# Convolution by pairs of channels on half the rows each, and a last stage with high and low parts side by side

## The chip, the cores and the metric

One Trainium2 chip; the program runs on 8 cores, each with its own 16 of the 128 batch entries and no exchange between them. The time is the device time of the slowest core, in microseconds (us). Engines: PE is TensorE's matmul, PEld its weight load, DVE is VectorE, ACT is ScalarE, POOL is GpSimd, SP is SyncE, whose queue issues most DMAs.

## What is computed

x is (128, 64, 1024): batch, channel, time. Four residual layers follow one another:

```python
mask = arange(L) < length[:, None]
u_m = u * mask[:, None, :]
K = 2.0 * einsum('hn,hnl->hl', Cs, exp(P)).real        # one kernel of 1024 taps per channel
y = causal convolution of u_m with K, over 2 * L by FFT, cut to L
x = x + (y + u_m * D[:, None]) * mask[:, None, :]
x = x + einsum('bnr,bor->bno', einsum('bni,bri->bnr', x, B1[id1]), A1[id1])    # rank 16, over time
x = x + einsum('bnr,bor->bno', einsum('bni,bri->bnr', x, B2[id2]), A2[id2])
x = x + einsum('bct,bcd->bdt', x, W[id3]) + bias[id3]^T                         # 64 x 64 over channels
```

The output is float32. The kernel works with pairs of float16 values, a high part and the low remainder, and adds the three products that matter.

## The kernel before

**Kernel tables.** The taps of each channel are built as products of two short factor tables: VectorE (`turns`, `tables`), ScalarE (`trig`, `decay`) and GpSimd (`angles`, `decay_arguments`, `weigh`) prepare them in four groups of channels (`GROUPS`: 8, 16, 20, 20), TensorE multiplies them (`kernel_products`), ScalarE and VectorE split the result into high and low (`high_k`, `low_k`) and `store_k` writes it to DRAM rows (`k_rows`), interleaved high and low.

**Convolution.** It is a matrix product with a Toeplitz table. For each channel h, SP's `load_toeplitz` reads the DRAM row so that each partition starts one tap later (272 KB, 64 partitions, 1088 taps of high and low). A DMA fills only half of the 128 partitions, the upper half for odd h (`upper`); VectorE's `copy_rows` (L687) makes the other half from it, shifted by 64 taps. The table ring has `TS` = 10 slots. TensorE's `convolve` (L841) then does 24 matmuls: 8 blocks d of 128 lags times three terms (high table x high x, high table x low x, low table x high x), with moving widths 128 - 16 d. Four channels share one of three PSUM banks (`CONV_BANKS`). For each chunk of four channels VectorE adds under the mask (`keep`, L707), ScalarE takes the high part (L480), VectorE the low part (L712). The reversed x (`x_back`) is split by `high_x` on ScalarE and `low_x` on GpSimd (L351); `load_x` and `load_x_back` are DMAs on GpSimd's queue.

**Adapter tables.** They are gathered by index, turned by TensorE in fp32 (`turn_b` L852, `turn_a` L860), split, and joined (`join` L873). These jobs stand between convolutions at the channels in `TURN_B`, `TURN_A`, `JOIN`. `high_a` and `low_a` (L728) split the A tables in place.

**Last stage.** For each of 8 pairs p of batch entries TensorE does, in this written order: the product of z with the third layer's matrix (`ps_q`, L921), turning the next pair back to channels by time (`turn_back`, L897, 16 matmuls), the mix (`ps_m`, L925), the next pair's down product (`down`, L909, 24 matmuls 64 wide), and ten matmuls 512 wide (L939, L943, L944). ScalarE copies q, keeps the turned high part and qh, and writes the lower half of the output; VectorE makes the low parts, scales z, and adds the bias to the upper half (L807). SP stores each pair's output.

Every engine runs its own program in order and waits on semaphores. VectorE's order around the convolution is written out by chunk n: one copy, keep(n), three copies, the low part of chunk n - 1, then adapter and kernel-table work.

Of the kernel before, what the change touches and what calls it, by code (L numbers as in the profile page):

```python
# [13 lines left out]
P = 128  # L14
# [3 lines left out]
H = 64  # L18
# [21 lines left out]
TS = 10  # L40
HALF = P // 2
TW = L + HALF
K_AT = (None, None, 1, 3)
K_AFTER = (None, None, 5, 13)
XHS = 3
CONV_BANKS = 3
# [12 lines left out]
           ("lag0", TC), ("eye2", H), ("z_scale", 4 * R), ("mix", 4 * R), ("ident", P), ("ident_b", P), ("ident_a", P))  # L59
# [11 lines left out]
def upper(h):  # L71
    return h % 2


def shape_constants():
# [15 lines left out]
    cols = np.arange(4 * R)  # L91
    own = (p[:, None] // H) == (cols // (2 * R))
    c[:, COL["z_scale"]] = own * np.where(cols // R % 2 == 0, 1 / A_SCALE**2, 1 / A_SCALE)
# [3 lines left out]
    c[cols, COL["mix"].start + cols] = 1.0  # L97
# [6 lines left out]
SPLIT_A = (3, 4, 5, 6, 9, 11, 12, 13)  # L104
GATHER_B, GATHER_A = (5, 7), (6, 8)
K_TABLES = (None, None, 0, 2)
IW_AT = 8


def beside(jobs, n):  # L110

    return [k for k, h in enumerate(jobs) if h // BANK_CH == n]
# [6 lines left out]
def storage(nc, ctx):  # L119
# [26 lines left out]
    m.x_back = sb("x_back", [P, XBS, XC, JB], F32)  # L146
    m.xt = sb("xt", [P, XS * XC // BANK_CH, JB, BANK_CH], F32)
    m.xh = sb("xh", [P, XHS, XC, JB], F16)
    m.xl = sb("xl", [P, XHS, XC, JB], F16)
    m.toep = sb("toep", [P, TS, TW, 2], F16)  # L150
    m.x1h = sb("x1h", [P, J, B, H], F16)
    m.x1l = sb("x1l", [P, J, B, H], F16)
# [5 lines left out]
    m.bth, m.btl = (sb(f"bt{part}", [P, J, B, 2 * R], F16) for part in "hl")  # L158
    m.a_hl = sb("a_hl", [P, PAIRS, L], F16)
    m.mix = sb("mix", [4 * R, PAIRS, 2, 4 * R], F32)  # L160
    m.wn = sb("wn", [P, PAIRS, H + 1], F32)
    m.iw = sb("iw", [P, PAIRS, P], F32)
    m.iwh = sb("iwh", [P, PAIRS, P], F16)
    m.iwl = sb("iwl", [P, PAIRS, P], F16)

    m.zf = sb("zf", [P, 4 * R], F32)
    m.qf = sb("qf", [4 * R, P], F32)
    m.qh = sb("qh", [P, P], F16)
    m.ql = sb("ql", [P, 2, P], F16)

    m.outt = m.toep[:, 0:2, :, :].rearrange("p s t a -> p s (t a)")[:, :, 0:2 * L].bitcast(F32)
    halves = m.toep[:, 2:4, :, :].rearrange("p s t a -> p s (t a)")
    m.xnh, m.xnl = halves[:, :, 0:L], halves[:, :, L:2 * L]
# [19 lines left out]
def program(nc, x, x_back, par, d_skip, consts, ids, b_tab, a_tab, w_tab, out):  # L193
    V, S, PE, GP = nc.vector, nc.scalar, nc.tensor, nc.gpsimd
    with ExitStack() as ctx:
# [3 lines left out]
        def sem(name):  # L199
# [17 lines left out]
        table_copied = sem("table_copied")  # L217
# [4 lines left out]
        w_gathered, iw_cleared, identity_added, iw_high, iw_ready = (  # L222
            sem(n) for n in ("w_gathered", "iw_cleared", "identity_added", "iw_high", "iw_ready"))
# [6 lines left out]
        ql_cleared = sem("ql_cleared")  # L230
# [6 lines left out]
        def conv_bank(n):  # L237
            return ps[:, n % CONV_BANKS, :]

# [13 lines left out]
        def turned(p):  # L253

            return ps[:, 2 * (p % 2):2 * (p % 2) + 2, :].rearrange("p s n -> p (s n)")
# [739 lines left out]
```

## Time and profile before

| | us |
|---|---|
| median of three runs (225.02 to 226.13) | 226.05 |
| the profiled execution | 225.69 |
| its span on the slowest core, core 6 | 223.9 |
| span of the other cores | 221.1 to 223.8 |
| mean granted TensorE clock, core 6 | 0.873 of 2.4 GHz |
| busy: PE, DVE, ACT, POOL | 134.8, 169.0, 70.7, 72.1 |

The span is counted from the first to the last instruction of a core; the execution's own time has 1.8 us around it. Stages on core 6: parameters and first kernel tables to 41.9 us, convolution to 176.3, last stage to 223.9. TensorE's busy time counts overlapping records once and their ends are modelled, so rates are read from the distance of starts. Details are in the rows further on.

### The profile page before, as it was taken

Reading aid. Unit: us, or ns where it says so; the run is one execution under the profiler, and the core shown is the slowest. Engines: PE = TensorE matmul, PEld = TensorE weight load, DVE = VectorE, ACT = ScalarE, POOL = GpSimd, SP = SyncE. Lnnn points to the kernel's source line nnn. Section 1 sums busy time; section 2 is a strip of 40 time slices with the busy share of each in tenths; the row PEclk is TensorE's granted clock in tenths of the full one; section 3 lists DMA queues with packets and bytes.
Section 4 is the critical chain, followed back from the end, with each engine's and each line's share of the span. In section 5 each row is a group of like instructions: output and inputs, shape, how many; then the busy total and the mean of one; then the engine's idle time right before and its main releaser. Section 6 shows DMA issues by size and latency. Waiting matters only on the chain.

```text
span 223.9 us, 5425 instructions; the slowest of 8 cores (221.1 to 223.9 us)
## 1 busy us (share of the span) xinstructions
PE 134.8 (60%) x2352; PEld 117.3 (52%) x2352; DVE 169.0 (75%) x275; ACT 70.7 (32%) x106; POOL 72.1 (32%) x65
## 2 busy tenths in 40 slices
PE   0000100631486519948694996857967399999982
PEld 0000000631486519948694996747966386556640
DVE  1899796999939993999499799699899824554441
ACT  2135053006401831254322224213331134334441
POOL 1578794665681096050063053080000000000000
PEclk9999999995558555996999599997999859999998
DMA  4996149725798635999999999997530001222233
GB/s 106 247 341 154 40 163 217 179 32 149 204 259 205 161 100 121 264 236 236 227 191 273 276 188 257 228 235 177 161 95 3 0 3 74 113 97 94 98 136 145
DMA packets 14010, 36.31 MB, mean 162 GB/s; under 512 B 5346, under 2 KB 5538, under 8 KB 13986
## 3 DMA queue, kind: packets, MB, share of 16 engines
q1 hardware_dynamic: 8850, 25.49, 44.6%
q0 software_dynamic: 2992, 10.23, 16.7%
q10 hardware_dynamic: 2144, 0.25, 0.9%
q8 instruction: 18, 0.29, 0.6%
q14 instruction: 6, 0.05, 0.1%
HBM read 31.47 MB, written 4.49 MB: 161 GB/s over the span
## 4 chain that ended last, share of the span: by engine, by line
DVE 51%; PE 30%; issue 8%; ACT 4%; POOL 2%; DMA 1%; ACTq 1%; SPq 0%; DVEq 0%
DVE toep L687 16%; PE ps L841 8%; DVE a_hl L728 5%; PE ps L939 5%; DVE xt L707 4%; PE ps L897 4%; PE ps L860 3%; PE ps L909 3%; DVE x1l L712 3%; DVE k_rounded L627 3%; DVE k_cu L650 2%; PE ps L944 2%; PE ps L925 2%; PE ps L943 2%; DVE work L574 1%
## 5 line engine op out<-in xcount | busy, mean ns | idle before, releaser
L841 PE MATMUL ps<-xh,toep 128*128 128x128 f16 (+7 forms) x1024 | 72.7, 211 | 28.0 <-DVE toep L687 25.2
L841 PEld LDWEIGHTS ps<-xh,toep 128*128 128x128 f16 x1024 | 68.3, 108 | 29.9 <-issue 15.2
L841 PE MATMUL ps<-xl,toep 128*128 128x128 f16 (+7 forms) x512 | 69.5, 211 | 0.1
L687 DVE COPY toep<-toep 64x2048 f16<-64x2048 f16 x64 | 52.5, 820 | 1.9
L841 PEld LDWEIGHTS ps<-xl,toep 128*128 128x128 f16 x512 | 51.8, 108 | 0.2 <-issue 0.2
L819 PE MATMUL ps<-k_v,k_u 128*32 128x32 f32 x128 | 2.6, 243 | 49.2 <-DVE k_v L656 49.2
L819 PEld LDWEIGHTS ps<-k_v,k_u 128*32 128x32 f32 x128 | 2.1, 153 | 49.4 <-issue 26.9
L480 ACT ACTIVATE x1h<-xt 128x512 f16<-128x512 f32 x16 | 10.0, 628 | 42.3 <-DVE xt L707 42.2
L707 DVE COPY_PREDICATED xt<-mask,ps 128x512 f32<-128x512 uint8 x16 | 11.8, 738 | 14.4 <-PE ps L841 14.1
L351 POOL TENSOR_TENSOR xl<-x_back,xh 128x1024 f16<-128x1024 f32 x8 | 17.2, 2145 | 1.2 <-ACT xh L432 1.1
L370 POOL DMA_DIRECT2D xt<-in_x x5 | 3.0, 608 | 42.0 <-DVE x1l L712 42.0
L728 DVE SCALAR_TENSOR_TENSOR a_hl<-work,a_hl 64x1024 f16<-64x1024 f32 x8 | 14.5, 1818 | 0.2
L712 DVE TENSOR_TENSOR x1l<-xt,x1h 128x512 f16<-128x512 f32 x16 | 12.0, 751 | 0.6
L800 DVE TENSOR_TENSOR ql<-ps,qh 64x128 f16<-64x128 f32 x8 | 2.3, 289 | 13.4 <-ACT qh L538 13.4
L786 DVE TENSOR_TENSOR toep<-ps,toep 128x1024 f16<-128x1024 f32 x8 | 9.7, 1215 | 2.6 <-ACT toep L527 2.5
L542 ACT ACTIVATE toep<-ps,wn 128x512 f32<-128x512 f32 x8 | 5.5, 687 | 17.4 <-PE ps L944 17.4
L527 ACT ACTIVATE toep<-ps 128x1024 f16<-128x1024 f32 x8 | 8.2, 1023 | 8.4 <-PE ps L897 8.4
L860 PE MATMUL ps<-const,work 128*128 128x64 f32 x64 | 9.2, 304 | 2.4 <-DVE btl L717 2.4
L432 ACT ACTIVATE xh<-x_back 128x1024 f16<-128x1024 f32 x8 | 8.4, 1046 | 7.2 <-DMA x_back<-in_x_back 6.1
L807 DVE TENSOR_SCALAR toep<-ps,wn 128x512 f32<-128x512 f32 x8 | 6.0, 750 | 5.6 <-PE ps L944 5.6
L860 PEld LDWEIGHTS ps<-const,work 128*128 128x128 f32 x64 | 8.7, 219 | 2.6 <-issue 2.6
L346 POOL TENSOR_TENSOR k_su<-k_su,par 128x640 f32<-128x640 f32 (+1 forms) x3 | 4.3, 1438 | 17.7 <-ACT k_cu L437 17.7
(134 smaller groups left out, 313.6 us busy)
## 6 DMA issues: line engine op xcount, KB each, us to landing
toep<-k_rows SPq DMA_DIRECT2D x64, 272.0 KB, 6.9
out<-toep SPq DMA_DIRECT2D x8, 512.0 KB, 2.7
x_back<-in_x_back POOLq DMA_DIRECT2D x6, 512.0 KB, 9.5
xt<-in_x POOLq DMA_DIRECT2D x5, 512.0 KB, 8.2
xt<-in_x SPq DMA_DIRECT2D x3, 512.0 KB, 9.7
x_back<-in_x_back SPq DMA_DIRECT2D x2, 512.0 KB, 6.8
const<-in_consts SPq DMA_DIRECT2D x1, 288.0 KB
mix<-in_consts SPq DMA_DIRECT2D x1, 256.0 KB
```

Source lines behind the costliest of these rows:

```text
L351: GP.tensor_tensor(m.xl[:, n % XHS, :, :], m.x_back[:, n % XBS, :, :], m.xh[:, n % XHS, :, :], ALU.subtract).then_inc(xl_ready, 1)
L432: S.activation(m.xh[:, n % XHS, :, :], m.x_back[:, n % XBS, :, :], ACT.Copy).then_inc(xh_ready, 1)
L480: S.activation(by_time(m.x1h, n), x_chunk(n), ACT.Copy).then_inc(x1h_ready, 1)
L687: V.tensor_copy(to, of).then_inc(table_copied, 1)
L707: V.copy_predicated(x_chunk(n), m.mask[:].rearrange("p j b h -> p (j b) h"), conv_bank(n).rearrange("p (h t) -> p t h", h=BANK_CH)).then_i ...
L712: V.tensor_tensor(by_time(m.x1l, n), x_chunk(n), by_time(m.x1h, n), ALU.subtract).then_inc(x1l_ready, 1)
L728: V.scalar_tensor_tensor(m.a_hl[others, p, :], m.a_s[rows, p // 2 % 2, :], A_SCALE, m.a_hl[rows, p, :], ALU.mult, ALU.subtract).then_inc(a ...
L786: V.tensor_tensor(m.xnl[:, p % 2, :], turned(p), m.xnh[:, p % 2, :], ALU.subtract).then_inc(xnl_ready, 1)
L841: last = PE.matmul(to[:, d * B:JB], m.toep[:, h % TS, cols, part], xs[:, slot, h % XC, 0:JB - d * B], start=(d == 0 and part == 0 and xs i ...
L860: last = PE.matmul(turned_a[:, j, :, :], m.a_s[:, k % 2, j * P:(j + 1) * P], const(m, "ident_a").rearrange("p (b l r) -> p b l r", b=4, l= ...
L897: last = PE.matmul(turned(p)[:, j * P:(j + 1) * P], xs[:, j, 2 * p:2 * p + 2, :].rearrange("p b h -> p (b h)"), m.ident[:], start=start, s ...
L939: PE.matmul(ps[:, 4 + half, :], w[:, p, :], xs[:, p % 2, cut], start=(i == 0), stop=False)
```

## The change

The convolution goes by pairs of channels. `channels(q)` gives channel `low` and `low + 4`; one table lies in partitions 0 to 63 and the other in 64 to 127 of the same slot, each loaded by its own DMA as before. `copy_rows` and its semaphore are gone. Each side is multiplied on its own 64 rows, in 16 blocks of 64 lags, and the two sides write different PSUM banks. x is laid out on the host so that a partition holds both 64-lag halves of its side's channel. The ring has 8 slots of two channels, there are four convolution banks (0, 1, 2, 7), and the orders of VectorE, ScalarE and GpSimd now go by groups of eight channels:

```diff
-TS = 10
+TS = 8
-CONV_BANKS = 3
+CONV_BANKS = (0, 1, 2, 7)
+def channels(q):
+    low = q // BANK_CH * XC + q % BANK_CH
+    return low, low + BANK_CH
...
-                    base = HALF if upper(h) else 0
-                    for d in range(J):
-                        cols = slice(base + P * d, base + P * (d + 1))
+                    pe.wait_ge(toep_loaded[q % TS], 32 * (q // TS + 1))
+                    for d in range(LAGS):
+                        first = d // 2
+                        cols = slice(HALF * d, HALF * d + P)
+                        of = slice((1 - d % 2) * JB, (2 - d % 2) * JB - first * B)
                         for part, xs in ((0, m.xh), (0, m.xl), (1, m.xh)):
-                            last = PE.matmul(to[:, d * B:JB], m.toep[:, h % TS, cols, part], xs[:, slot, h % XC, 0:JB - d * B],
+                            for side in range(2):
+                                rows = slice(HALF * side, HALF * (side + 1))
+                                to = conv_bank(2 * group + side)[:, i * JB + first * B:(i + 1) * JB]
+                                last = PE.matmul(to, m.toep[rows, q % TS, cols, part], xs[rows, slot, i, of],
...
                 tables(1)
-                for h in range(0, BANK_CH):
-                    copy_rows(h)
                 low_k(1)
-                make_mask()
                 turns(2)
-                for n in range(CHUNKS):
+                make_mask()
+                tables(2)
+                for n in range(XCHUNKS):
+                    for h in of_group(n):
+                        for jobs, do in ((TURN_B, low_b), (TURN_A, low_at), (JOIN, keep_mix)):
+                            if h in jobs:
+                                do(jobs.index(h))
+                    keep(2 * n)
+                    keep(2 * n + 1)
+                    if n < 2:
+                        low_k(n + 2)
+                    low_x1(2 * n)
+                    low_x1(2 * n + 1)
+                    if n == 0:
+                        turns(3)
+                        tables(3)
```

kernel_products(2) and (3) now stand behind pairs 3 and 7 in TensorE's order (behind channels 5 and 13 before).

In the last stage the high and low parts of x after the first layer lie side by side (`m.x1`), and those of the B tables (`m.bt`). The turned matrix of one batch entry then has 64 rows of high and 64 of low parts, and the down product takes all four combinations in 16 matmuls. Scaling and the zeroing of foreign blocks move from z to q (`q_scale`, on VectorE; q was copied by ScalarE). q's product for the next pair is issued behind the output's matmuls. The output's matmuls are split by batch entry and by rows:

```diff
+                    for b in range(2):
+                        for j in range(J):
+                            last = PE.matmul(turned(b)[:, j * P:(j + 1) * P], m.x1[:, j, 2 * p + b, :, :].rearrange("p s h -> p (s h)"),
+                                             m.ident[:], start=True, stop=True)
...
                     for half in range(2):
-                        for i, (w, xs) in enumerate(((m.iwh, m.xnh), (m.iwh, m.xnl), (m.iwl, m.xnh))):
-                            PE.matmul(ps[:, 4 + half, :], w[:, p, :], xs[:, p % 2, cut], start=(i == 0), stop=False)
+                        for b in range(2):
+                            PE.matmul(ps[own[b], 4 + half, :], m.iwh[:, 2 * p + b, :], m.xn[:, p % 2, b, cuts[half]],
+                                      start=True, stop=False, skip_group_check=True)
                     pe.wait_ge(ql_ready, p + 1)
+                    def low_terms(half, stop):
+                        for b in range(2):
+                            PE.matmul(ps[own[b], 4 + half, :], m.iwl[:, 2 * p + b, :], m.xn[0:H, p % 2, b, cuts[half]],
+                                      start=False, stop=stop, skip_group_check=True)
+                            last = PE.matmul(ps[own[b], 5 - half, :], m.ql[HALF:P, own[b]], m.a_hl[HALF:P, p, cuts[1 - half]],
+                                             start=False, stop=stop, skip_group_check=True)
+                        return last
+                    low_terms(0, False).then_inc(first_lows_added, 1)
                     for half in range(2):
-                        PE.matmul(ps[:, 4 + half, :], m.qh[:], m.a_hl[:, p, cut], start=False, stop=False)
-                        last = PE.matmul(ps[:, 4 + half, :], m.ql[:, p % 2, :], m.a_hl[:, p, cut], start=False, stop=True)
+                        PE.matmul(ps[:, 4 + half, :], m.qh[:], m.a_hl[:, p, cuts[half]], start=False, stop=False, skip_group_check=True)
+                    pe.wait_ge(first_lows_added, p + 1)
+                    last = low_terms(1, True)
                     last.then_inc(mixed_done, 1)
+                    if p + 1 < PAIRS:
+                        mix_q(p + 1)
```

Both turned halves are now kept as they are: entry 0 by ScalarE, entry 1 by VectorE (`keep_first`, `keep_second`), where ScalarE took the high part and VectorE subtracted before.

## Rows read from the trace of the kernel before

**Rows 1.** Page, part 1: engine, busy us (share of span), instructions

```profile
PE 134.8 (60%) x2352; PEld 117.3 (52%) x2352; DVE 169.0 (75%) x275; ACT 70.7 (32%) x106; POOL 72.1 (32%) x65
```

**Rows 2.** Busy us (instructions) of PE, PEld, DVE, ACT, POOL by stretch; PE clock, DMA share, GB/s

```profile
41.90:63.50 21.60, 9.21 (x196) 8.64 (x192) 20.78 (x27) 6.71 (x9) 14.15 (x11) 0.71 0.58 138
60.00:70.00 10.00, 6.40 (x138) 6.12 (x138) 6.43 (x8) 0.87 (x2) 6.24 (x6) 0.59 1.03 256
63.50:90.00 26.50, 17.11 (x329) 16.57 (x322) 19.27 (x25) 8.03 (x12) 13.96 (x13) 0.59 0.65 164
90.00:165.00 75.00, 58.35 (x1131) 56.95 (x1128) 65.25 (x87) 23.62 (x29) 18.84 (x15) 0.91 0.94 226
63.50:176.30 112.80, 83.52 (x1672) 81.35 (x1664) 95.35 (x128) 33.96 (x44) 32.80 (x28) 0.84 0.78 189
187.60:216.00 28.40, 28.40 (x325) 17.81 (x325) 14.09 (x24) 12.21 (x24) 0.00 (x0) 1.00 0.28 112
```

**Rows 3.** Groups by line: engine, operation, shapes, count, busy us, mean ns

```profile
L687 DVE COPY toep<-toep 64x2048 f16<-64x2048 f16 x64 | 52.5, 820 | 1.9
...
L860 PE MATMUL ps<-const,work 128*128 128x64 f32 x64 | 9.2, 304 | 2.4 <-DVE btl L717 2.4
...
L852 PE MATMUL ps<-const,b_s 128*128 128x128 f32 x64 | 8.1, 280 | 1.1 <-DVE atl L722 1.0
```

**Rows 4.** Who waited for whom: us in total, times, longest

```profile
PE ps L841 <- DVE toep L687: 25.2, 16, 7.4
...
SPq L310 <- PE ps L841: 75.3, 48, 6.1
```

**Rows 5.** Timeline, PE: start, length, line, shape, at 1.2 GHz (first) and 2.4

```profile
63.59 0.31 PE L841 MATMUL ps<-xl,toep 128*128 128x128 f16 x1
...
65.07 0.31 PE L841 MATMUL ps<-xl,toep 128*128 128x128 f16 x1
...
129.96 0.22 PE L841 MATMUL ps<-xl,toep 128*128 128x128 f16 x1
...
130.71 0.17 PE L841 MATMUL ps<-xl,toep 128*128 128x16 f16 x1
...
130.82 0.22 PE L841 MATMUL ps<-xl,toep 128*128 128x128 f16 x1
```

**Rows 6.** Instructions of L819 at 62.6 us: shortest, median, longest ns, starts

```profile
L819 PE MATMUL ps<-k_v,k_u x40: 241/241/263, 62.6 to 63.1; 128*32 128x32 f32 x40
```

**Rows 7.** Timeline, DVE: start, length, line, shapes

```profile
28.42 5.33 DVE L627 TENSOR_SCALAR k_rounded<-k_tu 128x512 f32<-128x512 f32 x1
...
46.78 0.32 DVE L660 TENSOR_TENSOR khl<-ps,khl 128x128 f16<-128x128 f32 x1
...
49.10 0.49 DVE L627 TENSOR_SCALAR k_rounded<-k_tu 128x640 f32<-128x640 f32 x1
...
176.35 0.73 DVE L707 COPY_PREDICATED xt<-mask,ps 128x512 f32<-128x512 uint8 x1
```

**Rows 8.** Timeline, POOL, from 41 us

```profile
41.10 1.76 POOL L341 TENSOR_TENSOR k_tu<-par,const 128x640 f32<-128x640 f32 x1 [2.13 <-DVE k_v L656]
```

**Rows 9.** Page, part 6: DMA issues, count, KB each, median us to landing

```profile
toep<-k_rows SPq DMA_DIRECT2D x64, 272.0 KB, 6.9
```

**Rows 10.** The chain that ended last, one pair of the last stage

```profile
187.60 0.36 PE ps L921 x2
187.96 1.00 PE ps L897 x16
188.96 0.42 PE ps L925 x2
189.38 0.81 PE ps L909 x24
190.18 1.29 PE ps L939 x6
191.48 0.22 PE ps L943
```

More of the change, by code:

```diff
@@ L66, with first_pair @@
 NIDS = B + QUADS + PAIRS
-def upper(h):
-    return h % 2
+def channels(q):
+    low = q // BANK_CH * XC + q % BANK_CH
+    return low, low + BANK_CH
+def first_pair(g):
+    return min(q for q in range(H // 2) if max(channels(q)) >= GROUPS[g][0])
 def shape_constants():
@@ L96, in shape_constants, with of_group @@
     c[p, COL["ident_a"].start + p] = A_SCALE
-    c[cols, COL["mix"].start + cols] = 1.0
+    c[p, COL["mix"].start + p // H * 2 * R + p % (2 * R)] = 1.0
     return c
 TURN_B, TURN_A, JOIN = (19, 31, 39, 46), (26, 34, 42, 51), (32, 41, 48, 56)
[L104 to L112, printed above, removed]
+SPLIT_A = (1, 1, 2, 2, 4, 4, 5, 6)
+GATHER_B, GATHER_A = (2, 3), (3, 4)
+K_AFTER = (None, None, 3, 7)
+IW_AT = 3
+def of_group(n):
+    return range(n * XC, (n + 1) * XC)
 class Core:
@@ L157, in storage @@
     m.ath, m.atl = (sb(f"at{part}", [P, J, 4, 2 * R], F16) for part in "hl")
-    m.bth, m.btl = (sb(f"bt{part}", [P, J, B, 2 * R], F16) for part in "hl")
+    m.bt = sb("bt", [P, J, B, 2, 2 * R], F16)
+    m.bth, m.btl = m.bt[:, :, :, 0, :], m.bt[:, :, :, 1, :]
     m.a_hl = sb("a_hl", [P, PAIRS, L], F16)
-    m.mix = sb("mix", [4 * R, PAIRS, 2, 4 * R], F32)
+    m.mix = sb("mix", [P, PAIRS, 2, 4 * R], F32)
     m.wn = sb("wn", [P, PAIRS, H + 1], F32)
[L162 to L167, printed above, removed]
+    m.iw = sb("iw", [P, B, H], F32)
+    m.iwh = sb("iwh", [P, B, H], F16)
+    m.iwl = sb("iwl", [H, B, H], F16)
+    m.zf = sb("zf", [P, P], F32)
+    m.qf = sb("qf", [P, P], F32)
     m.qh = sb("qh", [P, P], F16)
-    m.ql = sb("ql", [P, 2, P], F16)
+    m.ql = sb("ql", [P, P], F16)
     m.outt = m.toep[:, 0:2, :, :].rearrange("p s t a -> p s (t a)")[:, :, 0:2 * L].bitcast(F32)
-    halves = m.toep[:, 2:4, :, :].rearrange("p s t a -> p s (t a)")
-    m.xnh, m.xnl = halves[:, :, 0:L], halves[:, :, L:2 * L]
+    m.xn = m.toep[:, 2:4, :, :].rearrange("p s t a -> p s (t a)")[:, :, 0:2 * L].rearrange("p s (b t) -> p s b t", b=2)
     m.ps = ctx.enter_context(nc.psum_tensor("ps", [P, 8, 512], F32))
@@ L747, in _ @@
                 tables(1)
[L748 to L749 removed]
                 low_k(1)
+                turns(2)
                 make_mask()
[L752 to L776 removed]
@@ L892, in turn_back @@
                         pe.wait_ge(ident_ready, 1)
[L893 to L898 removed]
+                    else:
+                        pe.wait_ge(xn0_ready, p)
+                        pe.wait_ge(xn1_ready, p)
+                    for b in range(2):
+                        for j in range(J):
+                            last = PE.matmul(turned(b)[:, j * P:(j + 1) * P], m.x1[:, j, 2 * p + b, :, :].rearrange("p s h -> p (s h)"),
+                                             m.ident[:], start=True, stop=True)
                     last.then_inc(turned_back, 1)
```

316 lines of the change are left out of this document (143 added, 173 removed).

## The prediction, made before the changed kernel was run

> **What bounds the kernel now.** I read the busy shares first, then the busy time by stretch, then who waits for whom, then single instructions. The shares name VectorE (DVE), 75% busy, ahead of TensorE (PE) at 60% [rows 1]. The stretches show where that matters [rows 2]: from 90 to 165 us VectorE is busy 65.25 of 75 us, and the DMA engines show a share of 0.94 at 226 GB/s, so two resources are nearly full and TensorE, 58.35 of 75 us by records that overlap, is not. From 187.6 to 216 TensorE is busy all 28.40 us and VectorE half of it. The kernel therefore has two regimes: a convolution (41.9 to 176.3 us) that is fed by VectorE and DMA, and a last stage (to 223.9 us) that is pure TensorE.
>
> The largest VectorE group is L687, the copy of each channel's table from one half of the partitions to the other: 64 x 820 ns = 52.5 us [rows 3]. TensorE's waits name it too: 25.2 us of the convolution's idle time end on it [rows 4]. SP's table queue waited 75.3 us for slots that a convolution had to free [rows 4], so DMA was paced by the consumers and not only by its own rate.
>
> **The change, part by part.**
>
> (a) *The copies.* 52.5 us of VectorE work go, of which about 51.6 lie in the convolution. VectorE keeps some 80 us of work over that stage, so it stops being a bound. What is late next is TensorE or DMA.
>
> (b) *TensorE's convolution.* Before, a channel is 24 weight loads and matmuls over 128 rows. Now a pair of channels is 96 over 64 rows: 16 lags x 3 terms x 2 sides. The moving widths still run from 128 down to 16, each used twice. The trace prices a channel at 0.86 us at granted 2.4 GHz (129.96 to 130.82) and 1.48 us at 1.2 GHz (63.59 to 65.07) [rows 5]. The narrow end shows a floor: from the last xl matmul, 16 wide, to the next channel's first xl there are three starts in 0.11 us (130.71 to 130.82), one of them 128 wide at 55 ns, so 27 ns for each of the 16-wide ones with their weight loads [rows 5]. If the two sides take turns, a pair costs 4 x 0.86 = 3.44 us (5.9 at 1.2 GHz), against 2 x 0.86 = 1.72 before. If they overlap, a step of two costs the larger of its width and two floors. With the floor of 27 ns a step is 54 ns at every width: 48 x 54 = 2.6 us. The only matmuls before on a part of the array are L819's, on 32-column parts: 40 records start within 0.5 us, 13 ns each [rows 6], though 32 columns in one pass take 27 ns at 1.2 GHz, the clock granted there. Parts of the array do overlap then, and the floor is lower: two of 13 ns make 26, the width sets nearly every step (6 steps each of 55, 48, 41, 35, 28 ns and 18 of 26), and a pair is 1.7 us. L819 splits columns, not rows, so it is near evidence, not the same thing. I take 2.4 us, between 1.7 and 2.6 and nearer the row with the same weight width; 3.44 stays as the other end.
>
> The Trainium skill says the same of the split ("TensorEngine Tiling (Array Packing)", Key Properties): different tiles load weights and multiply in parallel; its Gotcha 1 asks that row tiles write different PSUM banks, which the change does with four convolution banks. By that rule a pair would cost 1.7 to 2.6 us; no row of before shows a row split.
>
> (c) *The start.* Kernel tables of the second group are no longer stored behind four copies: low_k(1) stood at 46.78 us [rows 7], behind the first four copies, and now comes at about 42.5, so the second group's tables load from about 46.5 us. The gain goes no further at once. turns(2) now begins at about 43, while GpSimd works on its four products from 41.10 on (1.7 us each, to 47.9) [rows 8]. With GpSimd so busy, the same rounding operation took 5.33 us at 28.42, against 0.49 us at 49.10 with GpSimd idle [rows 7]. I cost this as a stall to 47.9: turns(2) to 52.5, tables(2) to 58, where they ended at 62.6. In VectorE's new order turns(3) follows the keeps of the first eight channels and meets GpSimd's next products in the same way: tables(3) at about 77.5 us. TensorE does eight pairs by then and waits for them, since kernel_products(3) stands after pair 7 in its order: it goes on at 78.3.
>
> (d) *The rest of TensorE's convolution stage.* 24 pairs x 2.4 = 57.6 us; the turns of the adapter tables stay, 8.1 + 9.2 us [rows 3]; the four joins, 24 matmuls each like L909's 0.81 us, are 3.2. That is 78.3 + 57.6 + 20.5 = 156.4 us.
>
> (e) *DMA.* From 46.5 us there are 56 tables of 0.2785 MB (272 KB each [rows 9]), 15.6 MB, and 7.8 MB of x, reversed x and gathers (15 pieces of 0.52 MB). 226 GB/s at a share of 0.94 [rows 2] makes 240 at full share: 23.4 MB / 240 GB/s = 97.5 us, so 144 us; the last table takes 6.9 us to land [rows 9] and its pair 2.4: 153 us. Each table is still one DMA over 64 partitions, and ring slots grow from 10 channels to 16, so the feed itself is not dearer. At 256 GB/s, which a full share gave from 60 to 70 us [rows 2], it would be 147. The two limits lie 3 us apart; where both are close each sometimes makes the other wait, and I take 158 for the end, against 176.3.
>
> (f) *The last stage.* Before, a pair of sequences is 0.36 + 1.00 + 0.42 + 0.81 + 1.29 + 4 x 0.215 = 4.74 us on TensorE [rows 10]. After: q's product 0.42 (128 weight columns as in L925); the down product 16 matmuls instead of 24, 0.54; the mix 0.42; turning back still 16, 1.00; then 14 matmuls 512 wide, twelve of them on a half or a quarter of the array. Four (iwh) are two column halves, eight (iwl, ql) are four quarters, two (qh) are whole. If all overlap they are 2 + 2 + 2 passes of 0.215 = 1.29; if none, 3.01. Changes of shape cost about 0.1 us between L897 and L925 now; I add 0.15. That is 3.8 us, or 5.5 with no overlap. The other engines have room: VectorE works 14.09 us over the six pairs of the stretch to 216, 2.35 each, and gains the scaling of q and a z twice as wide, some 0.4; ScalarE works 12.21, 2.0 each, and loses q's copy [rows 2]. q's scaling (on VectorE now, 0.28) lies beside the next down product (0.54), which is its cover; gone, it would add 0.4 per pair. Saving 8 x 0.94 = 7.5; at the seam 0.8 is lost, since the last eight channels now end together and VectorE has two keeps and two subtractions behind them instead of one of each (0.73 at 176.35 [rows 7]). From the last convolution to the end: 223.9 - 176.3 = 47.6 before, 41 after.
>
> The sum: 158 + 41 = 199 us of span; the profiled execution took 225.69 with a span of 223.9, so 1.8 lies outside: **201 us**. That execution is 0.36 below the median of 226.05.
>
> **The rivals.**
>
> *The halves take turns (slower).* Place: the matmuls of the two sides in the convolution. Price: a pair is 3.44 us warm; the end is 78.3 + 20.5 + 24p, and with the last stage's row quarters in turn too (8 passes instead of 6, +3.4) the time is 145 + 24p. From p = 3.4 us it is no longer faster than before: warm it gives 227, and with the first eight pairs at 1.2 GHz (granted 0.59 from 63.5 to 90 [rows 2]), 8 x 2.5 / 2 = 10 us more: 237. I name 233. Against: the 13 ns of L819. For: those are column parts with separate output partitions, while row parts share output partitions.
>
> *The feed binds lower.* If tables come only at the 189 GB/s that the whole stretch averaged [rows 2], 23.4 MB take 124 us: 170.5 + 9 + 41 + 1.8 = 222; half way between that and the 240, 212. For: the share was already 0.94. Against: SP waited 75.3 us for slots. Beside it stands the Trainium skill ("SBUF — State Buffer", The DMA port swizzle): 64 partitions reach half of the ports, 196 GB/s at 1 MiB, and two transfers to both halves together gain 6%. By that the estimate is 15.6 MB / 196 GB/s = 80 us for tables, and with 7.8 MB at 240 GB/s, 112 us: 211. The trace with 226 GB/s over a mix of both kinds neither proves nor excludes it.
>
> *The last stage gains nothing.* Shape changes or quarters in turn: 4.7 per pair and the convolution as forecast: 208.
>
> *Better.* Pair 1.7 us, so that TensorE would be done by 140, and 256 GB/s: the feed ends the convolution at 147, 190 in all.
>
> **How the numbers follow.** Forecast 0.58 (192 to 210), lower feed 0.13 (212), last stage 0.05 (208), better 0.10 (190), turns 0.14 (233). The range 188 to 217 leaves out the turns and the extremes of the feed and of the fast case. A difference under 0.5% is about what a measurement of this kernel can't tell from none. Faster is everything but the turns: 0.86; of these, warm turns give no change, 0.03, and the rest is slower, 0.11.
>
> **What would show it.** Starts of the two sides' matmuls in the profile after: 25 ns or less apart with a pair at 1.7 to 2.6 us confirms the overlap; 3.4 us refutes it. Two sides at 27 ns each throughout mean that the floor is per instruction. TensorE's waits should fall on the tables' DMA (feed) or on the kernel tables before pair 8 (start); table latencies above 10 us with a DMA share near 1 after 78 us say feed. VectorE's busy time should fall from 169 to about 118 us. L841's successor should end at about 158 us, and the last stage repeat every 3.8 us. Wrong would be: a pair above 3.4 us, or feeding waits of tens of us.

## The result: slower, 232.05 us, and the profile after

The changed kernel took 232.05 us, the median of four runs (231.04 to 234.34), beside 226.09 us for the kernel before in the same comparison; the ratio is 1.029 (1.019 to 1.038). It is slower, by 1.9 to 3.8%. The ratios in this text leave out slow executions, mostly ones in which the cores of one die ran over 1% longer at a lower granted clock; the medians hold them. The profiled execution took 231.75 us with a span of 230.0. The forecast was 201.0.

The first row gives the busy shares, as [rows 1] does for the kernel before. The second gives the fetches of the instruction queue (times, MB, share of the DMA engines). The third says of which engines the chain that ended last is made.

```profile
PE 137.3 (60%) x3856; PEld 120.6 (52%) x3856; DVE 120.5 (52%) x237; ACT 76.1 (33%) x102; POOL 67.8 (30%) x63
...
q8 instruction: 30, 0.49, 1.0%
...
PE 55%; DVE 19%; issue 19%; POOL 2%; DMA 1%; ACT 1%; SPq 0%; DVEq 0%
```

VectorE fell from 169.0 to 120.5 us, as it should, and nothing took its place: no engine is above 60%. What is new is the third row. "Issue" is time in which an engine waited for nothing that the profile shows. In the kernel before it was 8% of the chain, and here it is 19%. TensorE's waits (us in total, times, longest) say where:

```profile
PE ps L808 <- DVE k_v L655: 44.4, 3, 27.1
PE ps L834 <- issue: 37.3, 18, 5.9
PE ps L904 <- DVE x L704: 2.8, 1, 2.8
PE ps L808 <- issue: 2.4, 1, 2.4
PE ps L866 <- issue: 0.7, 1, 0.7
```

The 25.2 us of waiting for copies [rows 4] are gone, no wait for a table's DMA is there, and the convolution's matmuls (L834) stood 37.3 us for no visible reason. The same view of the kernel before has 2.7 us of such waits:

```profile
PE ps L841 <- issue: 2.7, 3, 1.3
```

The stretches, in the columns of [rows 2]:

```profile
41.90:63.50 21.60, 13.53 (x548) 12.92 (x546) 15.22 (x22) 7.82 (x11) 16.46 (x14) 0.84 0.76 170
63.50:90.00 26.50, 11.80 (x429) 11.30 (x431) 11.69 (x17) 10.44 (x13) 8.70 (x9) 0.67 0.96 219
90.00:165.00 75.00, 58.31 (x1716) 55.75 (x1712) 26.76 (x46) 21.30 (x25) 17.71 (x14) 0.80 0.79 197
165.00:188.80 23.80, 19.03 (x722) 18.18 (x717) 11.17 (x27) 6.28 (x8) 0.00 (x0) 0.86 0.02 5
188.80:230.00 41.20, 33.38 (x400) 21.30 (x400) 24.49 (x44) 17.18 (x26) 0.00 (x0) 0.96 0.26 103
```

From 165 us on all tables are there (a DMA share of 0.02) and VectorE is half idle, and the convolution still needs 23.8 us. It ends at 188.8 us instead of 176.3. The last stage then takes 41.2 us, where it took 47.6. So 12.5 us were lost before the last stage and 6.4 gained in it.

TensorE's timeline inside one pair of channels shows both what worked and what did not (start, length, line, shapes, idle before):

```profile
47.00 0.22 PE L834 MATMUL ps<-xl,toep 64*128 64x128 f16 x2
47.05 0.27 PE L834 MATMUL ps<-xh,toep 64*128 64x128 f16 x4
...
48.54 0.17 PE L834 MATMUL ps<-xl,toep 64*128 64x16 f16 x2
48.57 0.19 PE L834 MATMUL ps<-xh,toep 64*128 64x16 f16 x3
49.96 0.18 PE L834 MATMUL ps<-xh,toep 64*128 64x16 f16 x1 [1.20 <-issue]
...
50.08 0.24 PE L834 MATMUL ps<-xl,toep 64*128 64x128 f16 x2
```

The two sides start together (x2, x4), and from 47.00 to 48.6 nearly a whole pair goes through. Then, of the last lag's first term, the one side ran in the group at 48.57 and the other came alone, 1.2 us later. Nothing is waited for in the code between the two sides of one lag. The chain (start, length, what) shows how the stops are spaced; TensorE's records count matmuls, and each has a weight load beside it, so x128 is 256 instructions:

```profile
72.03 3.35 issue
75.38 3.93 PE ps L834 x128
79.31 1.44 issue
...
83.20 5.86 issue
89.06 3.68 PE ps L834 x119
92.75 3.33 issue
...
104.79 1.66 issue
106.45 2.37 PE ps L834 x128
108.82 3.83 issue
...
162.64 1.82 PE ps L834 x96
```

The last row is a pair without a stop: 96 matmuls, two channels, 1.8 us. In many places TensorE works 128 matmuls and stops, works 128 and stops. Not every block ends in a stop: between 167.85 and 179.59 us, where slow turns of adapter tables lie between the pairs, three blocks (382 matmuls) went through in 11.7 us without one. A fetch of the code queue carries 0.49 MB / 30 = 16 KB, and the page's instructions agree with the count: 2 x 3856 / 30 = 257 for each fetch; before, 2 x 2352 / 18 = 261. The theory from here on is that **TensorE runs out of code**: a block of 256 matmuls and loads is worked off in 2.4 us at granted 2.4 GHz (106.45), and the next block isn't there yet. With nothing else on the DMA queues the fetches can be seen one by one; this is the DMA view of 176 to 186 us, in 40 slices of 0.25 us:

```profile
GB/s 0 0 0 0 0 0 0 66 0 0 0 0 0 0 0 0 0 0 0 0 0 66 0 0 0 0 0 0 0 0 0 0 0 0 0 0 66 0 0 0
...
q8 instruction: 3, 0.05, 2.3%
```

The chain's stops in the same stretch are these:

```profile
179.59 0.65 issue
...
183.14 0.83 issue
...
186.54 1.43 issue
```

The fetches start 14 and 15 slices, some 3.6 us, apart. Between two stops lie 2.6 to 2.9 us of work, and the stops last 0.7 to 1.4. Each stop ends (180.25, 183.97, 187.98) some 2.5 to 3 us after a fetch has started, and the next fetch starts 1 us after each of the first two ends. While tables fill the queues the stops are longer, up to 5.9 us.

The Trainium skill ("Runtime: NRT & Kernel Launch", Instruction fetch mechanics) describes the same blocks, 16 KiB or 256 instructions, fetched by the sequencer's own DMA queue while the current block runs, and calls the cost "mostly hidden". By that rule there would be next to no waits here. The block size agrees with this trace, and so does the rule for the kernel before (2.7 us in all); for this kernel the 37.3 us decide against it.

### The profile page after: what moved, and what is told of

Same layout as the page of the kernel before. It is cut to its first block, busy times and chain, and to the rows that moved or that the text cites. A ratio compares the mean times of both kernels' runs of the same rounds, so it can differ in the third digit from the quotient of the medians.

```text
span 230.0 us, 8395 instructions; the slowest of 8 cores (221.4 to 230.0 us)
## 1 busy us (share of the span) xinstructions
PE 137.3 (60%) x3856; PEld 120.6 (52%) x3856; DVE 120.5 (52%) x237; ACT 76.1 (33%) x102; POOL 67.8 (30%) x63
## 4 chain that ended last, share of the span: by engine, by line
PE 55%; DVE 19%; issue 19%; POOL 2%; DMA 1%; ACT 1%; SPq 0%; DVEq 0%
PE ps L834 29%; PE ps L853 5%; PE ps L845 5%; PE ps L892 3%; DVE k_rounded L626 3%; PE ps L947 2%; PE ps L941 2%; PE ps L955 2%; PE ps L866 2%; PE ps L904 1%; DVE mask L675 1%; DVE work L573 1%; DVE k_tu L627 1%; DMA const<-in_consts 1%; PE ps L925 1%
## 5 line engine op out<-in xcount | busy, mean ns | idle before, releaser
L834 PE MATMUL ps<-xh,toep 64*128 64x128 f16 (+7 forms) x2048 | 75.0, 211 | 28.0 <-issue 28.0
L834 PEld LDWEIGHTS ps<-xh,toep 64*128 64x128 f16 x2048 | 69.0, 106 | 28.1 <-issue 27.1
L834 PE MATMUL ps<-xl,toep 64*128 64x128 f16 (+7 forms) x1024 | 72.4, 211 | 9.3 <-issue 9.3
L834 PEld LDWEIGHTS ps<-xl,toep 64*128 64x128 f16 x1024 | 54.0, 106 | 12.9 <-issue 12.9
L709 DVE TENSOR_TENSOR bt<-ps,bt 128x1024 f16<-128x1024 f32 x4 | 4.9, 1225 | 35.2 <-ACT bt L462 35.2
L353 POOL TENSOR_TENSOR xl<-x_back,xh 128x1024 f16<-128x1024 f32 x8 | 17.4, 2170 | 15.6 <-ACT xh L432 15.5
L482 ACT ACTIVATE x<-xt 128x512 f16<-128x512 f32 x16 | 9.8, 631 | 29.0 <-DVE xt L699 21.4
L704 DVE TENSOR_TENSOR x<-xt,x 128x512 f16<-128x512 f32 x16 | 11.3, 746 | 6.6 <-ACT x L482 6.1
L845 PE MATMUL ps<-const,b_s 128*128 128x128 f32 x64 | 11.3, 350 | 0.0
L771 DVE CAST toep<-ps 128x1024 f16<-128x1024 f32 x8 | 9.8, 1225 | 1.3 <-PE ps L892 1.3
L845 PEld LDWEIGHTS ps<-const,b_s 128*128 128x128 f32 x64 | 10.4, 254 | 0.1
```

Source lines behind the costliest of these rows:

```text
L353: GP.tensor_tensor(m.xl[:, n % XHS, :, :], m.x_back[:, n % XBS, :, :], m.xh[:, n % XHS, :, :], ALU.subtract).then_inc(xl_ready, 1)
L482: S.activation(by_time(m.x1h, n), x_chunk(n), ACT.Copy).then_inc(x1h_ready, 1)
L704: V.tensor_tensor(by_time(m.x1l, n), x_chunk(n), by_time(m.x1h, n), ALU.subtract).then_inc(x1l_ready, 1)
L771: V.tensor_copy(m.xn[:, p % 2, 1, :], turned(1)).then_inc(xn1_ready, 1)
L834: last = PE.matmul(to, m.toep[rows, q % TS, cols, part], xs[rows, slot, i, of], start=(d == 0 and part == 0 and xs is m.xh), stop=(d == LA ...
L845: last = PE.matmul(turned_table[:, j, :], m.b_s[:, k % 2, j * P:(j + 1) * P], const(m, "ident_b"), start=True, stop=True)
```

## Experiments

The rival to the code theory is that a stop is a hidden wait for the tables' transfers or for the clock. The table gathers all runs. Issue waits are those of TensorE after its first products, for the slowest core and as the mean over the eight cores; "end" is the end of the convolution on the slowest core, taken as the start of VectorE's last keep (176.35 us before [rows 7]). Five times are of one execution each: new convolution with old last stage, widths in two halves, two terms, quarter tables, and the first of the ring of four.

| kernel | TensorE instructions | fetches | issue waits, us (mean) | end, us | time, us |
|---|---|---|---|---|---|
| before | 4704 | 18 | 2.7 (2.9) | 176.3 | 226.09 |
| changed | 7712 | 30 | 40.4 (39.0) | 188.8 | 232.05 |
| old convolution, new last stage | 4640 | 18 | 2.0 (1.8) | 182.5 | 226.81 |
| the same, last stage's copies on ScalarE | 4640 | 18 | 5.1 (4.1) | 179.6 | 223.24 |
| new convolution, old last stage | 7776 | 30 | 43.0 (39.6) | 189.5 | 238.77 |
| before, each width in two halves | 7776 | 30 | 17.6 (15.2) | 197.4 | 246.56 |
| changed, two terms of three | 5664 | 22 | 30.4 (31.1) | 168.1 | 211.41 |
| changed, quarter tables | 7712 | 30 | 22.6 (23.6) | 164.4 | 207.91 |
| changed, ring of four | 7712 | 30 | 36.7 (34.9) | 181.6 | 225.32 |
| the same, timed again | 7712 | 30 | 35.7 (37.1) | 184.5 | 230.99 |
| one matmul for both sides | 4640 | 18 | 0.5 (0.1) | 174.8 | 217.56 |
| one matmul, earlier fourth tables | 4640 | 18 | 0.0 (0.0) | 174.3 | 216.41 |
| one matmul, earlier, ring of four | 4640 | 18 | 0.0 (0.2) | 171.8 | 213.95 |

**One half of the change at a time.** The first keeps the convolution over 128 rows with its copies and takes the new last stage; the second does the opposite. What the first adds to VectorE is this:

```diff
-                V.tensor_tensor(m.iw[half, :, H * b:H * (b + 1)], m.wn[half, :, 0:H], ...
+                for copy in range(2):
+                    V.tensor_tensor(pairs[H * copy:H * (copy + 1), :, b, :], m.wn[half, :, 0:H], ...
...
+                for row in (2 * own, 2 * own + 2 * R):
+                    V.tensor_scalar(m.mix[row:row + R, p, :, own + R:own + 2 * R], ...
```

> The convolution of before, the last stage of after. Both theories put the loss into the convolution and the gain into the last stage, so they agree here: the pair period in the last stage falls from 4.74 to about 3.95 us, TensorE's idle time without a releaser stays near the 2.7 us of before, and the time is 226.1 - 8 x 0.79 = about 220 us (218 to 222). If the last stage gave nothing, 226.

> The convolution of after, the last stage of before. If the parts add, 232 + 6 = about 238 us, with the convolution ending near 188 us of the span as in after, and with TensorE idle without a releaser for some 35 to 40 us.

The first took 226.81 us (median of ten), ratio 1.005 (1.001 to 1.009): my expectation of about 220 missed. Its last stage does gain: from the end of the convolution at 182.45 to 224.2 are 41.8 us. But its convolution ends 6 us later. VectorE, which sets that convolution's pace, was busy 176.9 us instead of 169.0; its group of mix copies has twice the count of before:

```profile
L734 DVE TENSOR_SCALAR mix<-ps 16x32 f32<-16x32 f32 x32 | 5.9, 186 | 0.9
```

The second took 238.77 us in its one execution, as expected, with the stops in full:

```profile
PE ps L830 <- issue: 37.4, 18, 5.3
PE ps L804 <- issue: 4.1, 1, 4.1
```

So the convolution alone brings the loss, and the last stage alone is worth its 6.4 us only where VectorE has room for its preparation.

**The copies of the last stage on ScalarE.** The second copies of the mix matrices and of the identity go from VectorE to ScalarE:

```diff
-                        for row in (2 * own, 2 * own + 2 * R):
-                            V.tensor_scalar(m.mix[row:row + R, ...
+                        row = 2 * own
+                        V.tensor_scalar(m.mix[row:row + R, ...
...
+                        S.activation(m.mix[row:row + R, p, :, own + R:own + 2 * R],
```

> The old convolution with the new last stage as in the first experiment, but the second copies of the mixing matrices and of the identity added to the weights are made by ScalarE instead of VectorE. If it was VectorE's extra preparation that moved the end of the old convolution from 176.3 to 182.45 us, the end moves back to 176 to 179 us and the run takes 219 to 223 us, ratio to the kernel before 0.97 to 0.985. If the last stage's form delays the convolution in another way (order, PSUM, ScalarE itself), the run stays at 225 to 228 us.

223.24 us (222.01 to 223.83), ratio 0.986 (0.981 to 0.992); the slowest core ends its convolution at 179.6 us. VectorE's work went to 172.5 us and three of the six lost microseconds came back. The direction is as expected; time, ratio and end all lie just outside the sizes that I had named. What keeps the other three isn't shown: VectorE still works 3.5 us more than before, and the issue waits are 5.1 us instead of 2.0.

**More code without a row split.** The kernel before, each matmul cut into two of half the width; same data, same copies.

```diff
-    last = PE.matmul(to[:, d * B:JB], m.toep[:, h % TS, cols, part], xs[:, slot, h % XC, 0:JB - d * B],
+    w = JB - d * B
+    for lo, hi in ((0, w // 2), (w // 2, w)):
+        last = PE.matmul(to[:, d * B + lo:d * B + hi], m.toep[:, h % TS, cols, part], xs[:, slot, h % XC, lo:hi],
```

> The kernel before, copies and all, with each convolution matmul cut into two of half the width: the same tables, the same columns, 3072 convolution matmuls instead of 1536. Code theory (TensorE waits for its own instructions, which come in blocks of 256, i.e. 128 loads and matmuls): stalls without a releaser of 1 to 5 us appear every 128 matmuls, 20 us or more in all against 2.7, some 30 blocks are fetched instead of 18, and the time rises to 240 us or more. Feed theory (the tables' DMA is late because both sides need it at once): nothing about tables changes, so the stalls do not appear, and the time stays within 226 to 232 (the 27 ns floor makes a channel 1.3 us instead of 0.86, under VectorE's pace of 1.8).

246.56 us, with these waits:

```profile
PE ps L843 <- issue: 17.6, 10, 4.8
PE ps L843 <- DVE toep L687: 13.5, 8, 7.0
```

The stops appear in the old kernel as soon as its code has 30 blocks. They are shorter than the 20 us I named as the least, since this kernel still waits for copies in between. Its 20 us of loss aren't code alone: TensorE's busy time rose from 134.8 to 157.7 us.

**Less code.** The changed kernel with two of the three terms:

```diff
-                        for part, xs in ((0, m.xh), (0, m.xl), (1, m.xh)):
+                        for part, xs in ((0, m.xh), (0, m.xl)):
```

> The kernel after without the third term (low table by high x), which leaves that part of the sum out; tables are loaded whole, so DMA traffic is unchanged, and TensorE's convolution has 4096 instructions instead of 6144. Code theory: 22 blocks instead of 30, eight waits fewer, each worth a period of 5 to 6 us less the work of 2.3: the time falls by 25 us or more, to about 200 to 207. Feed theory: the same tables at the same rate, so 228 to 232.

211.41 us, 22 fetches, 20.6 us faster than the changed kernel with every table still loaded in full. If the feed had set the pace, a third less work on TensorE would have moved little. So this run speaks against the feed, but only in part for the code: TensorE's busy time fell by 15.5 us (137.3 to 121.8) and its issue waits by 10.0 (40.4 to 30.4). The gain was expected at 25 us and more. The size is off: the waits per block stayed as they were (30.4 us for 22 blocks, 40.4 for 30), and the remaining stops of the convolution's line are longer, 27.1 us for 11 (after the join another 3.3) against 37.3 for 18.

**Less DMA, the same code.**

```diff
+                        w = TW if q < TS else TW // 4
-                                     bass.AP(m.k_rows.tensor, (h * KPAD + 1) * 2, [[2, HALF], [1, 2 * TW]])
+                                     bass.AP(m.k_rows.tensor, (h * KPAD + 1) * 2, [[2, HALF], [1, 2 * w]])
```

> The changed kernel, but from the ninth pair of channels on a table's transfer brings only the first quarter of its taps (the rest of the buffer keeps what an earlier pair left, so the sums are not the reference's). Every matmul and weight load stays, so the code is as long as before; the tables' bytes fall to a quarter. Theory (TensorE waits for its own code, and the fetch takes as long as it does because the DMA queues are full of table packets): the count of fetches stays at 30, but the distance between fetches in the convolution falls from 5 to 9 us to about the 3.6 us seen at 177 to 188 us where the DMA is idle, the issue waits of the convolution's matmul line fall from 37.3 us to 15 to 25 us, and the run takes 210 to 218 us. Rival A (code alone, the load on the DMA has no part in it): issue waits stay at 35 to 40 us, run 230 to 233 us. Rival B (the transfers of the tables are the limit and the issue waits are hidden transfer waits): issue waits nearly vanish, below 8 us, and the run takes 195 to 203 us.

207.91 us. The waits and the stretch from 90 to 165 us (columns of [rows 2]):

```profile
PE ps L835 <- issue: 20.1, 17, 4.0
```

```profile
90.00:165.00 75.00, 61.58 (x2194) 58.50 (x2186) 35.82 (x70) 25.25 (x30) 14.30 (x12) 0.91 0.34 92
```

Both parts of the theory hold. The stops remain, 17 of them, though the DMA share is 0.34 instead of 0.79, so they are not the tables (rival B). They are shorter, 20.1 / 17 = 1.2 us each against 37.3 / 18 = 2.1, so how long a fetch takes does hang on what else is on the DMA (rival A is out). The time fell by 24 us, 2 more than the range. The waits, as means over the cores, explain 39.0 - 23.6 = 15 of them. The rest goes with the clock: the granted one is 0.91 in this stretch where it was 0.80, and TensorE's busy time, for the same 3856 matmuls, is 128.6 us where it was 137.3.

**A shallower queue.** Four instead of eight slots of tables per side, in the changed kernel (`TS = 8` becomes `TS = 4`), so that fewer packets stand ahead of a fetch.

> The changed kernel with four instead of eight slots of tables per side, so at most 8 tables rather than 16 are queued ahead of a fetch. The bytes and the instructions are unchanged. Theory with the depth of the queue as what a fetch waits behind: the fetches come closer together, issue waits fall from 37.3 us to 20 to 30 us and the run takes 218 to 228 us. Theory with the share of the DMA engines as what matters, not the depth: issue waits stay within 34 to 40 us and the run at 230 to 236 us. Rival (the feed of tables binds): a shallower ring can only hurt, waits of the matmul line for the tables' DMA appear, several us of them, and the run takes 236 us or more.

> The changed kernel with the ring of four again, now timed in rounds beside the kernel before, since one look cannot tell 225 from 230 us when the changed kernel's own executions run from 231.0 to 234.3. If the depth of the tables' queue has a part in how long a fetch of code takes, the median is 223 to 228 us and the ratio to the kernel before 0.985 to 1.01, below the changed kernel's 1.019 to 1.038. If the first look was a lucky execution, 229 to 233 us.

The first execution took 225.32 us; five more had a median of 230.99 (227.67 to 236.1), ratio 1.020 (1.012 to 1.029), which overlaps the changed kernel's 1.019 to 1.038. The mean issue waits of the two profiles are 34.9 and 37.1 us against 39.0. An effect of the depth isn't shown, and a small one, of some 2 us, isn't excluded; a single execution, 5.7 us below the later median, was too little to go by. Only the amount that moves (the run before this) is shown to matter.

**Half the code for the same result.** If code is the limit, a form with fewer and larger matmuls should win even at more columns. One matmul over all 128 rows takes both channels of a pair: x is held twice, with zeros in the rows of the other side, and the outputs lie side by side in one bank. A pair is 48 matmuls of up to 256 columns instead of 96 of up to 128; there are still no table copies. The low halves of x are made by VectorE instead of GpSimd. A pair is now two neighbouring channels, and the ring has seven slots instead of eight (`TS = 7`).

```diff
-            for side in range(2):
-                rows = slice(HALF * side, HALF * (side + 1))
-                to = conv_bank(2 * group + side)[:, i * JB + first * B:(i + 1) * JB]
-                last = PE.matmul(to, m.toep[rows, q % TS, cols, part], xs[rows, slot, i, of],
+            last = PE.matmul(own[:, :, first * B:JB], m.toep[:, q % TS, cols, part], xs[:, slot, i, :, of],
...
+                    for side in range(2):
+                        S.activation(m.xh[:, n % XHS, :, side, :], m.x_back[:, n % XBS, :, :], ACT.Identity, scale=sel(side))
```

> The changed kernel, but the two sides of a pair of channels are computed by one matmul over all 128 rows instead of two over 64: the x values carry zeros in the other side's rows (VectorE and ScalarE write both copies), so a pair takes 48 matmuls of up to 256 columns instead of 96 of up to 128. The code is as short as the old kernel's, no table copies are made, and the new last stage is kept. Code theory: q8 fetches fall from 30 to 18 or 19, issue waits of the convolution's line from 37.3 us to under 8 us; the matmuls of a pair take about 3.0 us warm (twice the columns of the old kernel's channel), 24 pairs x 3.0 = 72 us against 24 x 1.7 = 41 us of work and 40 us of waits in the changed kernel; with the full DMA feed (153 us to the end of the tables) and the last stage of 41 us the run takes 208 to 220 us, most likely 214, faster than both kernels. Rival (the tables' feed or the low clock is what kept TensorE waiting, not code): 228 to 236 us, with waits on the tables' DMA or with matmuls at double length filling what the issue waits were.

217.56 us, ratio 0.964 (0.959 to 0.969), faster than both kernels and within the 208 to 220 us expected. TensorE's waits, and parts of the chain:

```profile
PE ps L837 <- issue: 0.5, 1, 0.5
```

```profile
113.84 3.05 PE ps L837 x48
116.89 0.71 PE ps L869 x24
117.60 3.05 PE ps L837 x48
```

A pair costs 3.05 us, against 1.8 in the changed kernel, and yet its convolution ends at 174.8 us instead of 188.8. The tables are the same bytes and the DMA share is as high (0.99 between 100 and 120 us), so neither the feed nor the copies' absence explains it. 256 instructions now take 256 / 96 x 3.05 = 8.1 us, and the fetches hide. That the ring has one slot less isn't the reason: even four slots less brought no effect that is shown. TensorE was granted 0.97 of its clock from 81.4 to 174.8 us, where the changed kernel had 0.81 from 81.2 to 188.8.

**A better start for it.** That kernel begins its long run of pairs at 81.4 us only, since GpSimd waited 12.5 us for a slot of x ahead of the fourth tables' arguments. Two operations change places:

```diff
-                load_x_back(4)
                 angles(3)
                 decay_arguments(3)
                 weigh(3)
+                load_x_back(4)
```

(and on VectorE the low half of the third group goes between `turns(3)` and `tables(3)`).

> The one-matmul kernel of the run before, with two things moved in the start only: on GpSimd the load of the fifth group of x (which waited 12.5 us for VectorE's low half and held back the arguments of the fourth set of kernel tables) goes behind the weighing of that set, and on VectorE the low half of the third group goes between the two steps of that set. No instruction is added or taken away. If the convolution of that kernel is now TensorE's own work (93.4 us from 81.4 to 174.8, of it 0.5 us of issue waits), the whole of it moves with its start: the fourth set's products start at 72 to 75 us instead of 80.4, the convolution ends at 166 to 170 us and the run takes 208 to 213 us. Rival: the feed of tables (DMA share 0.99 and 0.96 between 100 and 140 us) binds close behind; then waits of the matmul line for the tables' DMA or a transfer appear and the run stays at 214 to 218 us.

The products of the fourth set came at 75.1 us, 5.3 earlier, and most cores' spans were 208 to 209 us. But the time is 216.41 (ratio 0.957, 0.951 to 0.963), above the 208 to 213 that I expected: in each execution one or two cores took 212 to 215, and the slowest counts. In the profiled one, cores 0 and 5 ended their convolution at 167.2 and 166.9 us, as expected, and core 2, the slowest, at 174.3. Its chain has this:

```profile
116.39 1.05 POOL b_s L355
117.75 15.55 DMA work<-in_a_tab,idx
133.34 2.96 PE ps L857 x16
```

A gather took 15.6 us to land. TensorE stood only 2.0 us for it; what followed cost more. These are core 2's wait and its stretches right after it (columns of [rows 2]):

```profile
PE ps L857 <- DMA work<-in_a_tab,idx: 2.0, 1, 2.0
```

```profile
134.00:137.00 3.00, 3.00 (x17) 2.75 (x17) 1.49 (x2) 2.93 (x4) 0.00 (x0) 0.53 1.05 246
137.00:140.00 3.00, 3.00 (x20) 2.61 (x19) 2.75 (x10) 2.22 (x3) 0.00 (x0) 0.50 1.04 266
```

The granted clock was 0.53 and 0.50 there, and 1.00 in the same stretches on core 0, which had no such wait. Six microseconds at half the clock cost about 3 more. The other late core, core 6 (212.6 us), had the same pair of events: a wait of 1.9 us and a granted clock of 0.53 from 134 to 137. I took the depth of the tables' queue for the cause and set `TS = 4`:

> The one-matmul kernel with the earlier fourth set, with four slots of tables per side instead of seven. In the kernel with seven slots most cores took 208 to 209 us, but in each execution one or two took 212 to 215: in its profile a gather of table a took 15.6 us to land at 117.8 us, while the median of such gathers was 10.4 us there and 5.9 us in the changed kernel with a ring of four. Theory (short transfers of GpSimd's queue queue behind the tables that are waiting): the gathers land in 5 to 8 us, no core falls behind by more than 3 us, and the run takes 209 to 213 us. Rival (the late gather has nothing to do with the depth of the tables' queue): gathers stay above 9 us, the slowest core at 213 to 216 us span and the run at 215 to 218 us. Against both: if four slots are too few to keep TensorE fed at 3.05 us per pair, its line waits for the tables' DMA and all cores get longer.

213.95 us, ratio 0.944 (0.937 to 0.950), the fastest of all, just above the 209 to 213 expected. The reason is not shown to be mine: gathers still took 9.1 us in the median where I expected 5 to 8, and in the slowest core's chain the late one is now a table:

```profile
128.77 15.00 DMA toep<-k_rows
```

Such late tables, of 13.3 to 15.3 us, stand in the chains of six of the eight cores, so lateness didn't go away. What went away is its aftermath: TensorE's waits for tables were 0.3 to 2.3 us on these six cores, none at a stretch longer than 1.4, and the granted clock stayed at 1.00 from 130 to 168 us on all eight. Why single transfers take 15 us, with the DMA engines nearly full, stays open, and so does whether the ring is what made the waits shorter.

## Why the prediction was wrong

**(a) Copies.** Right. VectorE's 52.5 us went, and its busy time is 120.5 where about 118 was forecast.

**(b) TensorE's pair.** The overlap was right, and better than taken: 1.8 us where I had 2.4 between 1.7 and 2.6. That is near my bound of 1.7, with the floor of 13 ns from L819. The Trainium skill ("TensorEngine Tiling (Array Packing)", Key Properties) states that different tiles load weights and multiply in parallel. The trace agrees, with 96 matmuls in 1.82 us at 162.64. The rival in which the sides take turns is out.

**(d) The step that failed.** It makes up the rest of TensorE's convolution from matmul times alone, 24 x 2.4 + 20.5 us, and so puts the supply of instructions at nothing; the runs showed 27.3 us of stops there. I priced the pair by its matmuls' widths and their floor, and never asked whether so many instructions arrive in time. The counts were in step (b): 24 weight loads and matmuls per channel of before, 96 per pair of now, so 96 instructions per pair become 192 in the same time. The convolution has 3072 matmuls instead of 1536, the whole program 30 blocks instead of 18. I listed as possible bounds VectorE, TensorE's array and DMA; TensorE's supply of code wasn't one of them, in the sum or among the rivals. In the kernel before, the issue waits were 2.7 us and looked like nothing. The signs I had named for being wrong, a pair above 3.4 us or tens of microseconds of waits for the feed, both stayed away.

**The size.** The stretch from the fourth set's products on can be compared with (d), by TensorE's waits and busy time in it:

```profile
PE ps L834 <- issue: 26.6, 14, 5.9
PE ps L866 <- issue: 0.7, 1, 0.7
```

```profile
81.20:188.80 107.60, 80.28 (x2576) 76.70 (x2576) 41.72 (x77) 32.13 (x38) 18.25 (x15) 0.81 0.64 156
```

I had a start at 78.3, 78.1 us of work and 1.6 for two limits that lie close: 158. It was a start at 81.2, 80.3 us of work and 27.3 us of stops: 188.8. So 27.3 of the 30.8 us are the stops themselves. The work came out as forecast by luck: at 1.8 us per pair it would have been 43.2 + 20.5 = 64 us, and the low clock (0.81 granted over this stretch, and 64 / 0.81 = 79; 128 matmuls took 3.93 us at 75.38 and 2.37 at 106.45) put some 16 on it, about what the oversized 2.4 had put there.

**(c) Start.** Near: tables(2) ended at 55.7 instead of 58, since the rounding at 42.75 took 1.37 us and not 5.33. The fourth set's products came at 81.2 instead of 78.3, and not for the reason forecast: its tables were done at 74.0, 3.5 us earlier than I had said, and TensorE, after 9.5 us of stops within its first eight pairs (4.69, 3.35 and 1.44 in the chain), wasn't there yet. The term was nearly right by luck.

**(e) Feed.** Not reached. TensorE waited for no table, a table landed in 6.8 us where it was 6.9 [rows 9], and the rival of a lower feed is out. The feed's own limit, 153 us in the forecast, stays untested: the kernels without the stops end at 171.8 to 174.8 us on their slowest cores, with TensorE busy nearly throughout, and the most that TensorE waited for tables in any of them is 2.3 us.

**(f) Last stage.** Near: two successive turns of x (L892) in the chain are 3.96 us apart where I said 3.8 and it was 4.74 [rows 10]; the stage took 41.2 us where I said 41.

```profile
195.95 0.89 PE ps L892 x16
...
199.91 0.89 PE ps L892 x16
```

What I costed at nothing there, the preparation of the second copies on VectorE, was free only because the copies of tables had gone. With the old convolution the end came 6 us later; three of these came back when the copies moved to ScalarE.

**The chances.** Slower had 0.11, all of it on the turns. The outcome came by a mechanism with no share at all, 15 us above the range.

## What to carry to other kernels

Count instructions as well as busy time. Where TensorE's stream of small matmuls and loads works off 256 instructions faster than the next 256 come, it stands at most blocks, and a split that doubles the instructions at the same array time can lose. Here fetches came 3.6 us apart with the DMA idle, and 5.4 to 8.3 us lay between the ends of the long stops while tables loaded; at 8.1 us per block there was next to no wait. The signs are issue waits between instructions that wait for nothing, at equal counts of 256, and a rising count of instruction fetches. Fewer, wider matmuls won here although each pair took 3.05 us on the array instead of 1.8.

## What the runs showed of the hardware

- Code for TensorE comes in blocks of 256 instructions (16 KB a fetch). With the DMA idle and 2.6 to 2.9 us of work per block, TensorE stood 0.7 to 1.4 us at a stop; a stop of the convolution's line took 1.2 us on average at a DMA share of 0.34, and 2.1 us (up to 5.9) in the changed kernel at 0.79. At 8.1 us per block it stood 0.5 us once. Three blocks that took 11.7 us together passed without a stop.
- Matmuls on the two halves of the rows, each with its own weights and bank, run side by side: two channels in 1.8 us at granted 2.4 GHz, where one channel over all 128 rows takes 0.86.
- The clock went down with the stops: the mean granted clock was 0.81 in the convolution with stops and 0.97 in the one without, and shorter stops with the same matmuls brought TensorE's busy time from 137.3 to 128.6 us. A single wait of 2.0 us was followed by 6 us at a granted clock of 0.53 and 0.50 (core 2 of the one-matmul kernel with the earlier fourth tables), which cost about 3 us more.
- Near a full DMA share a single transfer can take 15 us where the median is 8 to 10, and eight cores give it eight chances: in the last but one kernel it held up two cores, and most of the others were done 5 us ahead of the slowest.
